# Attention inside a macaron block: the order of work as one string of letters, with another head and tail

## The diff under test

One string of letters, HEAD + STEP x 6 + LAST, now gives the order on TensorE, ScalarE and VectorE, from the V projection to the fourth output projection. STEP has the letters that ORDER had. In HEAD the V projection (V, one of four feature quarters of a token tile), the last turn of Q and K (q), the maxima units and the first scores are in another order, and the maxima of group 0 are moved in two chains (j, T), the first one for tokens 0 to 511. LAST puts the turns (a) and projections (p) of token tiles 0 to 3 between the last groups' scores and values; its scores use other PSUM banks. Quad 0 of the last pair of `parts` is written to DRAM by a DMA of its own, and the loads of `rows` for group 0 wait for that one. `probs` has five buffers in place of three. TensorE leaves out waits that an earlier wait covers. The last tile of each feed-forward part uses the 96 rows that hold weights.

```diff
-RING = 3
+N_PROBS = 5
+EARLY_OUT = 4
+F_LAST = F - (FT - 1) * P
...
-ORDER = ("smsmv", "ssomvT", "ssmv", "smsmv", "smvm", "sv", "smsmv", "smvosm", "smv", "smv", "smsmv", "smmsv")
-ORDER_0 = ("mmTmmmmm", "", "", "", "", "", "smsmv", "smsmv", "smmv", "smv", "smsmv", "smsmv")
...
+HEAD = ("VVVVrVqmmVVVVrmmVVVVVmVVVjVVVVVVTVmmVVmmVmVmVmVVVmmmsmmmjsmmsmTmsmvmmsmvmsmmsmsmsmvvmsmmmv")
+STEP = ("j smsmv ssomvT ssmv smsmv smvm sv smsmv smvosm smv smv smsmv smmsv ")
+LAST = ("ssvssvjTssosvsssssvvvssvssosvvvvssosasvvsapssapsspssvvvasspvvvo")
...
+def letters():
+    return HEAD + STEP * (NQ - 2) + LAST
...
+def stream():
+    last = range(NT - 2, NT)
+    kinds = {
+        "V": [("project_v", t, dt) for t in range(NT) for dt in range(DT)],
+        "q": [("qk_turn", NT - 1)],
+        "r": [("rest", t) for t in last],
+        "m": [("max", g, k) for g in range(NQ) for k in range(len(UNITS))],
+        "j": [("join", c) for c in range(NQ + 1)],
+        "T": [("maxT", c) for c in range(NQ + 1)],
+        "s": [("score", g, u, i) for g in range(NQ) for u in range(NG) for i in range(n_exps(u) // 2)],
+        "v": [("value", g, u) for g in range(NQ) for u in range(NG)],
+        "o": [("out", g, b) for g in range(NQ) for b in range(2)],
+        "a": [("attn", t) for t in range(EARLY_OUT)],
+        "p": [("project", t) for t in range(EARLY_OUT)],
+    }
+    kinds = {letter: iter(things) for letter, things in kinds.items()}
+    order = [next(kinds[letter]) for letter in letters() if letter != " "]
+    assert all(next(things, None) is None for things in kinds.values())
+    return order
...
-def banks_of(s, score):
-    if s == NQ:
-        return (1, 4, 5, 6) if score else (0,)
-    return (0, 1, 2, 3) if s < 0 else (0, 1, 2, 3, 4, 5, 6)
+RING_FIRST = (0, 1, 2, 3)
+RING = (0, 1, 2, 3, 4, 5, 6)
+RING_LAST = {True: (1, 3, 5, 6), False: (0,)}
...
+def chain(c):
+    if c < 2:
+        return 0, slice(c * HALF, (c + 1) * HALF)
+    return c - 1, slice(0, S)
...
+ATTN_BANK = [2 + (t % 2 if t > EARLY_OUT else 0) for t in range(NT)]
+PROJ_BANK = [4 + (t % 2 if t > EARLY_OUT else 0) for t in range(NT)]
...
-        probs = place("probs", [P, 3, QH, HALF], F32, B + 48 * KB)
+        probs_of = [place(f"probs{i}", [P, QH, HALF], F32, where + i * 8 * KB)
+                    for i, where in enumerate((B + 48 * KB,) * 3 + (xnT_at - 8 * KB,) * 2)]
...
-                sp.dma_start(qk_scr.rearrange("n c p r t -> r (n c p) t")[:, :, j * 2 * P:(j + 1) * 2 * P],
-                             parts[:, j % 2].bitcast(F32).rearrange("r n c p t -> r (n c p) t")
-                             ).then_inc(parts_out[j % 2], 16)
-            for j in range(2):
-                sp.wait_ge(parts_out[j], 16 * NT // 4)
-            def move_max(g):
-                sp.wait_ge(ring_a_used, FILLS["maxT", g][3])
-                if g >= 2:
-                    sp.wait_ge(max_in[(g - 2) % SLOTS], 2 * 16 * ((g - 2) // SLOTS + 1))
-                sp.dma_start(max_scr[g % 2].rearrange("p a j t c -> (p a j t) c"), maxT[:, :]).then_inc(max_out, 16)
-                sp.wait_ge(max_out, 16 * (g + 1))
+                last = j == NT // 2 - 1
+                for n, landed in ((slice(0, 1), quad0_out), (slice(1, DT), parts_out[j % 2])) if last else \
+                        ((slice(0, DT), parts_out[j % 2]),):
+                    sp.dma_start(qk_scr.rearrange("n c p r t -> r n (c p) t")[:, n, :, j * 2 * P:(j + 1) * 2 * P],
+                                 parts[:, j % 2, n].bitcast(F32).rearrange("r n c p t -> r n (c p) t")
+                                 ).then_inc(landed, 16)
...
+            sp.wait_ge(parts_out[0], 16 * NT // 4)
+            sp.wait_ge(quad0_out, 16)
             load_rows(0, slice(HALF, S))
+            move_max(0)
             load_rows(1)
+            sp.wait_ge(parts_out[1], 16 * NT // 4)
             sp.wait_ge(v_clipped, NT)
-            for s in range(NQ):
-                move_max(s)
-                if s + 2 < NQ:
-                    if s + 2 >= SLOTS:
-                        sp.wait_ge(pv_done, NG * (s + 3 - SLOTS))
-                    load_rows(s + 2)
+            for g in range(NQ):
+                move_max(g + 1)
+                if g + 2 < NQ:
+                    if g + 2 >= SLOTS:
+                        sp.wait_ge(pv_done, NG * (g + 3 - SLOTS))
+                    load_rows(g + 2)
...
-                gate_up(FT - 1, 0)
+                gate_up(FT - 1, 0, rows=F_LAST)
                 down(FT - 2, 1)
-                down(FT - 1, 0, last=True)
+                down(FT - 1, 0, last=True, rows=F_LAST)
...
+            def project_v(t, dt):
                 cols = slice(t * P, (t + 1) * P)
-                if t == EARLY_FROM:
-                    pe.wait_ge(clipped, 2 * NT)
-                atleast(pe, v_clipped, t - (V_LEAD - 1))
-                for dt in range(DT):
-                    for k in range(*early_uses(t, dt)):
-                        if k == 0:
-                            pe.wait_ge(rows_early, 16 * n_rows_dma)
-                        if k == EARLY:
-                            pe.wait_ge(rows_in[0], 16 * n_rows_dma)
-                        max_unit(0, k)
-                    ins = three_pass(v_ps[t % V_LEAD][:, :], xnT_hi[:, dt, cols], xnT_lo[:, dt, cols],
-                                     wv_hi[:, dt, :], wv_lo[:, dt, :], dt == 0, dt == DT - 1)
-                ins.then_inc(v_done, 1)
+                if dt == 0:
+                    atleast(pe, v_clipped, t - (V_LEAD - 1))
+                ins = three_pass(v_ps[t % V_LEAD][:, :], xnT_hi[:, dt, cols], xnT_lo[:, dt, cols],
+                                 wv_hi[:, dt, :], wv_lo[:, dt, :], dt == 0, dt == DT - 1)
+                if dt == DT - 1:
+                    ins.then_inc(v_done, 1)
...
+            def wait_used(n):
+                if n > waited["ring_a_used"]:
+                    pe.wait_ge(ring_a_used, n)
+                    waited["ring_a_used"] = n
+            def wait_read(n):
+                if n > waited["probs_done"]:
+                    pe.wait_ge(probs_done, n)
+                    waited["probs_done"] = n
+            def wait_v():
+                if not waited["v_clipped"]:
+                    pe.wait_ge(v_clipped, NT)
+                    waited["v_clipped"] = NT
             def wait_banks(what):
                 taken, used, read, n = FILLS[what]
-                atleast(pe, ring_a_used, used)
-                atleast(pe, probs_done, read)
+                if min(taken) < 4 and not waited["clipped"]:
+                    pe.wait_ge(clipped, 2 * NT)
+                    waited["clipped"] = 2 * NT
+                if max(taken) >= 4 and not waited["v_clipped"]:
+                    wait_v()
+                    pe.wait_ge(qkT_done, NT)
+                wait_used(used)
+                wait_read(read)
...
+                if k == 0 and g == 0:
+                    pe.wait_ge(rows_early, 16 * n_rows_dma)
+                if k == (0 if g else EARLY):
+                    pe.wait_ge(rows_in[g % SLOTS], 16 * n_rows_dma * (g // SLOTS + 1))
...
+                if (g, u, i) == (0, 0, 0):
+                    pe.wait_ge(max_first, 2 * 16)
+                elif (u, i) == (0 if g else HT, 0):
+                    pe.wait_ge(max_in[slot], 2 * 16 * (g // SLOTS + 1))
...
+            for what, *of in ORDER:
+                if what == "project_v":
+                    project_v(*of)
+                elif what == "qk_turn":
+                    qk_turn(*of)
+                elif what == "score":
+                    scores(*of)
+                elif what == "value":
+                    values(*of)
+                elif what == "max":
+                    max_unit(*of)
+                elif what == "maxT":
+                    max_turn(*of)
+                elif what == "out":
+                    out_turn(*of)
+                elif what == "attn":
+                    attn_turn(*of)
+                elif what == "project":
+                    out_project(*of)
...
+            attn_turn(EARLY_OUT)
+            for t in range(EARLY_OUT, NT):
                 if t + 1 < NT:
                     attn_turn(t + 1)
+                ln_turn(4, t - EARLY_OUT)
                 out_project(t)
-                if 0 <= t - LN_BEHIND < HT:
-                    ln_turn(4, t - LN_BEHIND)
...
+                group = g * NG + u
+                probs = probs_of[group % N_PROBS]
+                if group == 0:
+                    act.wait_ge(part1_done, NT)
+                if group == 3:
+                    act.wait_ge(v_done, NT)
+                if i == 0:
+                    atleast(act, pv_done, group + 1 - N_PROBS)
```

More of the change, by code:

```diff
@@ L117 @@
 HALF_END = (HT - 1, NG - 1)
-LAG = 6
-ORDER = ("smsmv", "ssomvT", "ssmv", "smsmv", "smvm", "sv", "smsmv", "smvosm", "smv", "smv", "smsmv", "smmsv")
-ORDER_0 = ("mmTmmmmm", "", "", "", "", "", "smsmv", "smsmv", "smmv", "smv", "smsmv", "smsmv")
[L129 to L151, removed]
@@ L187, in fills @@
```

(176 more changed lines are left out.)

88 lines of the change are left out of this document (21 added, 67 removed).

## What the kernel has to compute

```python
x = x + 0.5 * ffn(layernorm(x))          # x: 1 x 1024 x 512
x = x + attn(layernorm(x))
x = x + 0.5 * ffn(layernorm(x))
# ffn: up, gate = x @ Wu.T, x @ Wg.T (1376 wide); y = (silu(gate) * up) @ Wd.T
# attn: 32 heads of 16
qkv = clip(x @ w_qkv.T, -8, 8); q, k = layer_norm(q), layer_norm(k)
scores = q @ k.T * 16 ** -0.5 + slope * (key_pos - query_pos), causal
out = softmax(scores) @ v @ w_out.T
```

## The kernel as it stood

| | us |
|---|---|
| median of 3 runs | 762.83 (762.75 to 763.78) |
| the profiled execution | 765.62, span 763.8 |
| TensorE busy (PE) | 729.2 (95%) |
| VectorE busy (DVE) | 451.0 (59%) |
| ScalarE busy (ACT) | 345.8 (45%) |
| GpSimd busy (POOL) | 40.4 (5%) |

### Its profile

The page is one execution under the profiler, slowest core; times in us unless marked ns, Lnnn a source line. Parts: engine busy times, 40 slices in busy tenths (PEclk is TensorE's granted clock), DMA queues, the critical chain, the costliest instruction groups (busy, mean ns, idle before and its releaser), DMA issues.

```text
span 763.8 us, 12118 instructions
## 1 busy us (share of the span) xinstructions
PE 729.2 (95%) x4472; PEld 504.7 (66%) x4472; DVE 451.0 (59%) x627; ACT 345.8 (45%) x637; POOL 40.4 (5%) x73
## 2 busy tenths in 40 slices
PE   4999999999999969899999999998999999999998
PEld 3788887888887845444444444443587888888886
DVE  5734456454678647878788788860277434443343
ACT  3433323443255620266776676777534333333331
POOL 4100001000112120000000000000011000000000
PEclk9999999999999995699999999999999999999999
DMA  8222632223013575415415315001002232232241
GB/s 315 66 101 82 248 123 84 82 85 121 1 56 111 176 253 86 73 24 94 80 20 94 71 27 96 5 3 44 1 2 83 86 120 82 83 117 90 82 137 55
DMA packets 23868, 67.99 MB, mean 89 GB/s; under 512 B 2932, under 2 KB 12148, under 8 KB 23364
## 3 DMA queue, kind: packets, MB, share of 16 engines
q1 hardware_dynamic: 23824, 67.39, 29.9%
HBM read 56.63 MB, written 12.06 MB: 90 GB/s over the span
## 4 chain that ended last, share of the span: by engine, by line
PE 87%; DVE 6%; ACT 3%; DMA 2%; issue 1%; SPq 1%; ACTq 0%; DVEq 0%
PE ring_ps L555 20%; PE ring_ps L557 20%; PE ring_ps L556 20%; PE ring_ps L757 9%; PE ring_ps L732 6%; PE ring_ps L692 6%; DVE maxp L1150 4%; PE ring_ps L741 2%; PE ring_ps L699 2%; ACT probs L935 1%; PE ring_ps L714 1%; PE ring_ps L663 1%; DMA qk_scr<-parts 1%; DMA raw<-w_ffn 1%; PE ring_ps L566 1%
## 5 line engine op out<-in xcount | busy, mean ns | idle before, releaser
L935 ACT ACTIVATE probs<-ring_ps 128x512 f32<-128x512 f32 (+2 forms) x320 | 155.1, 562 | 112.8 <-PE ring_ps L741 97.2
L1150 DVE TENSOR_REDUCE maxp<-ring_ps 128x2 f32<-128x1024 f32 (+5 forms) x163 | 173.0, 1097 | 40.0 <-PE ring_ps L699 19.9
L555 PE MATMUL ring_ps<-xnT_hi,gu_hi 128*128 128x512 f32 x352 | 140.6, 399 | 3.0 <-DVE xnT_lo L987 2.7
L557 PE MATMUL ring_ps<-xnT_hi,gu_lo 128*128 128x512 f32 x352 | 139.9, 398 | 0.0
L556 PE MATMUL ring_ps<-xnT_lo,gu_hi 128*128 128x512 f32 x352 | 139.9, 397 | 0.0
L1028 DVE TENSOR_TENSOR hid<-ring_ps,silu 128x512 f32<-128x512 f32 x44 | 30.4, 691 | 100.5 <-PE ring_ps L557 95.0
L757 PE MATMUL ring_ps<-probs,v_aug 128*32 128x512 f32 (+3 forms) x768 | 83.8, 508 | 3.3 <-ACT oT L915 2.6
L692 PE MATMUL ring_ps<-rows 52*128 52x512 f32 (+3 forms) x384 | 75.8, 435 | 11.3 <-DMA rows<-bias_scr 6.4
L856 ACT ACTIVATE hid_hi<-hid 128x512 fp32r<-128x512 f32 x44 | 27.8, 632 | 129.2 <-DVE hid L1028 129.2
L555 PEld LDWEIGHTS ring_ps<-xnT_hi,gu_hi 128*128 128x128 f32 x352 | 66.8, 190 | 20.2 <-DVE xnT_lo L987 3.1
L557 PEld LDWEIGHTS ring_ps<-xnT_hi,gu_lo 128*128 128x128 f32 x352 | 66.7, 190 | 16.2
(11 more groups left out here) (83 smaller groups left out, 814.0 us busy)
## 6 DMA issues: line engine op xcount, KB each, us to landing
raw<-w_ffn SPq DMA_DIRECT2D x44, 768.0 KB, 4.3
qk_scr<-parts SPq DMA_DIRECT2D x4, 2048.0 KB, 7.3
rows<-qk_scr SPq DMA_DIRECT2D x28, 256.0 KB
rows<-qk_scr SPq DMA_DIRECT2D x36, 128.0 KB
raw_qkv<-w_qkv SPq DMA_DIRECT2D x1, 3072.0 KB, 11.2
x_tok<-x SPq DMA_DIRECT2D x8, 256.0 KB, 5.2
y<-x_tok SPq DMA_DIRECT2D x8, 256.0 KB, 3.6
xn<-w_out SPq DMA_DIRECT2D x1, 1024.0 KB, 4.8
```

The costliest lines, as they stand in the source:

```text
L555: pe.matmul(dst, a_hi, b_hi, start=start, stop=False)
L557: return pe.matmul(dst, a_lo, b_hi, start=False, stop=stop)
L935: act.activation(dst, src, ACT.Exp).then_inc(probs_done, 1)
L1150: ins = dve.reduce_max(dst, src, AX_X)
```

## On the chip

Run time went down by 1.2%.

The changed kernel took 754.60 us (median of 5 runs, 750.67 to 755.15), the kernel before beside it 763.61 us (762.75 to 763.96): ratio 0.9875, 95% interval 0.9855 to 0.9895, or 9.0 us faster. The profiled execution took 750.67 us, with a span of 748.9, and is the fastest of its kernel; that of before (span 763.8) lies about 2 us over its own median. So the 14.9 us between the two spans overstate the change. A second profile of the changed kernel (the first experiment) has a span of 753.9 and starts at the same slow clock as the one before; the two are compared stage by stage here, at the same marks (all in us; the marks are DMA issues and first matmuls of the timelines).

What follows compares the result with a forecast made beforehand. TensorE was taken to bound the kernel, busy 729 of 763.8 us. From 762.8 us, 10 for the head, 2.5 for the tail and 1 for the steps were subtracted, giving 749.3 us, range 742 to 757.

Steps and rivals of the forecast that it cites:

- The 96 rows of the last tile give nothing: Last feed-forward tile: with 96 rows it streams as many columns as before, so no gain.
- The head gains 10 us: Head: 15 us at best from earlier row loads and V pieces moved ahead, taken as 10 us for new gaps.
- The late rows (tokens 512 to 1023 of group 0) start 4 us earlier: Head: quad 0 written first, so the 12 row loads start 4 us before 277.78 and end near 282.4, not 286.4.
- A wait of about 2.4 us before the first maxima units: Head, near 263.6 us: a new TensorE wait of about 2.4 us, keeping part of the stretch at the low clock.
- From about 282 us on, VectorE is the bound: Head: 31 maxima units with two clips take about 38 us, so it ends near 321 against 336.
- The tail gains 2.5 us: Tail: early projections fill gaps and some slow clock, less a newly opened chain; net gain 2.5 us.
- The chain opened behind the last output turn: Tail: the chain formerly hidden by projection 0 opens about 1.6 us beside the 0.9 us there already.
- The gaps to be filled: Tail: early projections fill gaps of 2.6 us before the values, and some slow clock.
- The six steps in the middle gain 1 us: Middle of the attention part: about 1 us from five probs buffers and dropped waits, with the step's letters unchanged.

Runs made afterwards that it cites:

- the first experiment: The changed kernel once more, no edit, beside the kernel before: 753.83 us (751.88 to 755.72), ratio 0.9841.

## Review

### Why the prediction was right in its number, and wrong in where the gain came from

The forecast was 749.3 us, in a range of 742 to 757; 754.60 us was measured, a gain of 9.0 us where 13.5 was expected. The direction and the range held. The sum behind them did not, and without 6.0 us of gain that it had no term for the time would have been about 760.6 us, above the range. That it fell inside is luck.

**The main cause is an address, which the sum had no term for.** The kernel before with nothing but 1,152 unused bytes per partition ahead of its statistics tiles took 757.38 us beside 763.37 (ratio 0.9921, 0.9896 to 0.9945): 6.0 us of the gain, at an unchanged order of work. The change moves three small tiles (`maxv`, `max_parts`, `maxT`) out of a region and ahead of it, and so shifts the split weights and hidden tiles by the same 1,152 bytes. In the shifted kernels 442 or 443 matmuls of the second feed-forward part start in 100 us, in the unshifted ones 434, in every profile taken (six of shifted kernels, two of unshifted), always at a granted clock of 1.00, which is the 2.4 GHz level. The forecast went through the diff for order, waits and sizes and took the feed-forward parts as untouched but for the 96 rows. They were not, and they are more than half the kernel, with TensorE busy throughout. By the mean gaps given further down, 1,056 gate and up matmuls of 6 ns less and 528 down matmuls of 1 ns less are about 6.9 us, an estimate; so the pace is enough for the measured 6.0 (4.2 to 7.9 us by the interval).

**The 96 rows of the last tile give nothing.** Right: with that part alone the kernel before took 764.22 us beside 764.85 (ratio 0.9990, 0.9967 to 1.0014).

**The head gains 10 us.** The term was mis-sized. With the old order of the head put back into the changed kernel it took 757.78 us against 753.83, so the new order gives about 3.9 us; the ranges (754.89 to 759.56, and 751.88 to 755.72) just overlap. What the first chain of maxima and the separate write of quad 0 give by themselves was not measured: with them and the old order the ratio to the kernel before is 0.9897, with the unused bytes alone 0.9921, within each other's intervals. Three of the steps under the term can be judged in the trace:

- *The late rows (tokens 512 to 1023 of group 0) start 4 us earlier, as quad 0 is written by itself.* This failed with the new order: their loads start 19.1 us behind the first load of `rows` in one profile and 274.57 - 254.16 = 20.4 us in the other, against 19.9 us before. With the old order of the head and quad 0 still written by itself it was 16.2 us, so the separate write does give about 4 us, and the new order takes them back. The write of quad 0 waits for VectorE's last `parts`. ScalarE had its share ready at 261.8, but VectorE came to it at 266.25, as it had to pass a clip of V whose products TensorE finished late. That lateness came from the next point.
- *A wait of about 2.4 us before the first maxima units, with some slow clock behind it.* Right: 2.8 us, and the clock was at 0.5 for 3.4 us in one profile and 6.8 us in the other. The forecast charged the wait to TensorE alone and did not follow it into VectorE's order, where, by the timeline, it delayed the very write that the rows wait for.
- *From about 282 us on, VectorE is the bound, with an end of the head 15 us sooner at best.* Partly right: VectorE was busy for 12.55 of 13 us from 290 on and 16.01 of 17 us from 310 on in the first profile, but for 13.86 of 17 us there in the second. But the end of the head, counted from the first load of `rows` to the maxima DMA of step 1, came 6.3 and 2.1 us sooner in the two profiles (78.08 and 82.23 us against 84.37), and 1.6 us of that came with the unused bytes alone (82.78 us). Over the whole head the clock was at 0.5 for 17.1 and 30.7 us, against 37.5 us before (the falls at 283 and 310 us, of 20.5 and 17.1 us): the execution with more of the low clock has the longer head.

**The tail gains 2.5 us.** Wrong: with the old tail put back the changed kernel took 752.26 us against 753.83, so the new one gains nothing. The chain opened behind the last output turn was forecast at 1.6 us; the trace has waits of 0.8 us for the last outputs and 1.4 us for the layer norm, 2.2 together. The gaps to be filled were mostly not there to fill: with the old tail in the changed kernel the waits for the output tile `oT` ahead of the values are 1.0 us and not the 2.6 us of the kernel before, while those for ScalarE's exp ahead of the scores are up from 0.5 to 2.1 us. The new tail takes away the 1.0 us and leaves 1.8 us of the others. Why the waits changed with the old tail in place is not shown.

**The six steps in the middle gain 1 us.** In the profiles 171.6 us became 171.2, so 0.4.

The terms as measured are 6.0 for the addresses, about 3.9 for the order of the head, 0.4 for the steps, and nothing or up to -1.6 for the tail: 8.7 to 10.3 us, against 9.0 in the first comparison and 11.0 (764.85 - 753.83) in the second. They come from runs beside different runs of the kernel before, so that they add up is a rough check. The forecast's head and tail were 8.6 us too high together, and 6.0 us that it had not seen made up for most of that.

### What to carry to other kernels

When tiles are moved, added or resized, everything allocated behind them moves too: compare the pace of matmuls in a stage that the change does not touch before giving the gain to the change. The test costs one line, an unused tile of the same size in the kernel before. And where a wait is added on the busiest engine, follow the other engines' in-order queues behind it, as their later work may be what the next transfer waits for.

### What the runs showed of the hardware that had not been expected

- **The pace of float32 matmuls depends on where the operands lie in SBUF.** With 128 x 512 outputs at the full clock, the starts in the feed-forward loops were 227 ns apart on average in the shifted kernels and 231 ns in the unshifted ones. The slow pace is not even: in the gate and up products of the unshifted kernels, gaps of 238 and 229 ns alternate over long stretches. By kind, the mean gaps of before and after are 233 and 227 ns for gate and up (stationary weights in the moved region, `xnT` outside it), 232.8 and 227.7 for Q and K (streamed weights in the moved region, `xnT` outside), and 228 and 227 for down (both operands in the moved region). For the output projection, with both operands in moved regions, it is 229 in both kernels. So, in these four kinds, it was slow before where one operand lies in a moved region and the other does not. The regions start at an offset of 384 bytes modulo 512 before and 0 after, counted from the first tile; `xnT` is at 0 in both. Whether the modulus, or the distance between the two operands, is what counts was not tried.
- **VectorE and GpSimd can exclude each other.** The 128 x 64 tensor_scalar from SBUF to SBUF took 4.01 and 3.88 us in the two profiles of the changed kernel, inside a 4.5 us operation of GpSimd, and 0.18 us with that operation moved away. The Trainium skill, page "SBUF — State Buffer", section "Who interferes with whom", says that a tensor_scalar of VectorE in a two-port mode and a GpSimd operation take a shared pair of SBUF ports as an exclusive lock, and that the later one is blocked until the first ends. The traces agree: the small operation ends at 280.58, 0.05 us behind GpSimd's (275.99 + 4.54), and in the second profile likewise (284.38 and 284.33). In which mode it ran no trace shows. VectorE's maxima reductions from PSUM, which in the kernel before ran beside the same GpSimd operation, kept their 1.2 us.
- **The start of an execution differs between executions.** The first feed-forward matmuls ran at half pace until about 20 us in the profile of before and in the second of the changed kernel, and at full pace from 13.15 us in the first. In three other profiles, the kernel before with 96 rows among them, they began at full pace and the clock was at 0.5 for 3.4 us from about 15 us on. In the six profiles of shifted kernels the first load of `rows` stands between 251.68 and 254.41 us, 2.7 us apart at the same work, as much as some terms of the sum.
